# Summing a head's four half sums in one strided VectorE reduce into PSUM, in the mixing stage of a four-stage block on eight cores

## The chip, the cores and the metric

The kernel runs on all 8 cores of one Trainium2 chip, as one program on each core with its own share of the batch and no exchange between them. The metric is the device time in microseconds of the slowest core. Engines are called PE (TensorE), DVE (VectorE), ACT (ScalarE), POOL (GpSimd) and SP (the queue that issues most DMAs).

## What is computed

The input x has 16 sequences of 256 rows by 512 columns; each core has two of them. Four residual steps follow each other: a gated long convolution ("mixing"), a mixture of experts, cross attention, and a second expert layer. The change lies in the first. Per head (32 heads of 8 rows) the reference is:

```python
kv = jnp.einsum('bhil,bhjl->bijhl', k_, v_)        # k_ = v_ = ctx, 8 x 8 products per head and position
y = jnp.fft.irfft(kv_f * kernel_f, n=fft_size)[..., :L]   # causal convolution over l with ssm_kernel[h]
out = y + kv * D[None, None, None, :, None]
out = jnp.einsum('bijhl,bhil->bjhl', out, q_)      # q_ = layernorm(x)
x = x + jnp.tanh(g_xattn[0]) * out
```

As k and v are the same, kv is symmetric in i and j, and only 36 of its 64 products are convolved.

## The kernel before

Positions lie on the 128 partitions (four blocks of 128, `LB`), and the two sequences of the core next to each other. For each head h:

- SP loads a skewed copy of the padded taps (`skew`, 256 KB, a ring of six, refilled when the head six before is convolved), so that the convolution becomes products of Toeplitz blocks.
- GpSimd (`products`, L242 and L244) and ScalarE (`squares`, L303) form the products kv for a group of four heads (`QUAD`).
- TensorE (`convolve`, L385) multiplies them into one of four PSUM banks `psY`. Head h waits for the gating of head h-4.
- VectorE (`gate`, L479, L481, L484) multiplies the result with the queries `qq` into eight slots of `z`: four direct terms and four mirrored terms, each 22 columns wide (`SLOTW`): 16 for the 8 rows of two sequences and 6 (`WRAP` * 2) that wrap around.
- GpSimd (L281) adds slots 0 to 3 and 4 to 7 into the four half sums `zs` (a ring of four: head h waits for `sum_ok` of head h-4).
- VectorE (`sums`, two heads later, `LAG`) adds half sums 0, 1 to 2, 3 into `zq` (L493). Behind the fourth head of a group it adds the two that are left, for all four heads (L499, into `o`), and then the wrapped columns onto the first six (L502, in `o`).
- ScalarE (L357) copies the group's 16 columns per head from `o` to `oc`.
- TensorE (`rows_back`, L397) transposes half of the heads back into PSUM bank `psO`, once after head 20 and once at the end, and VectorE (`add_rows`, L507) adds them to x. Normalised x is then transposed (`turn`, L407) for the next step, the first two tiles into `psQ`, which earlier took the transposed queries.

Every engine works through its own list in the order in which it is written, with semaphores between them; nothing reorders it. VectorE's list is, per head h: `gate(h)`, `sums(h-2)`, and at fixed heads something else: heads 10 to 13 each split a piece of the expert weights (`gu_lo`, L532), head 16 the router's (L536), head 21 `add_rows(0)`, head 22 statistics (L446), head 25 a normalisation (L465). GpSimd's is, per head, the half sum (L281), behind each fourth head the products of the group two later, and behind nine of the heads (`PIECES`) a split of some weights (L256 to L265). ScalarE has, ahead of its first copy L357, the queries (L319), and the four conversions of expert weights `gu_hi` (L341), each of which waits for its DMA; then it copies group by group, with `cr_hi` (L360, waits for a DMA) behind the first two. After mixing all engines meet at a barrier (at about 103 us), and the expert step begins.

Of the kernel before, what the change touches and what calls it, by code (L numbers as in the profile page):

```python
# [9 lines left out]
ACT = mybir.ActivationFunctionType  # L10
# [122 lines left out]
def mix_phase(nc, sem, s, d, m, mrows):  # L133
# [8 lines left out]
    RING = 4  # L142
    LAG = 2
    x, ident, mhalf, th, xn_tiles = m["x"], m["ident"], m["mhalf"], m["th"], None
    zhi, zlo, w_hi, w_lo, cr_hi, cr_lo, r_hi, r_lo = (m[n] for n in ("zhi", "zlo", "w_hi", "w_lo", "cr_hi", "cr_lo", "r_hi", "r_lo"))
# [6 lines left out]
    with ExitStack() as ctx:  # L152
# [8 lines left out]
        qq = sb("qq", [P, LB, MH, 2 * PAIRW])  # L161
        z = sb("z", [P, RING, LB, 8, SLOTW]); zs = sb("zs", [P, RING, LB, 4, SLOTW])
        r_raw = sb("r_raw", [P, LB, NE])
        zq = sb("zq", [P, 2, QUAD, LB, 2, SLOTW]); o = sb("o", [P, 2, QUAD, LB, SLOTW]); oc = sb("oc", [P, LB, MH, PAIRW])
        taps_pad = nc.dram_tensor("taps_pad", (MH, PADW), F32, kind="Internal").ap()
        psY = [ps(f"psY{i}") for i in range(4)]
        psQ = [ps(f"psQ{i}") for i in range(2)]
        psO = [ps(f"psO{i}") for i in range(BC)]
        psZ = psQ + psY[0:2]

# [5 lines left out]
        xn_ok = sem("mix_xn_ok"); qt_ok = sem("qt_ok"); qq_ok = sem("qq_ok"); kv_ok = sem("kv_ok"); sq_ok = sem("sq_ok"); gu0_in = [sem(f"gu0_in{k}") for k in range(LB)]; conv_ok = sem("conv_ok")  # L176
        z_ok = sem("z_ok"); half_ok = sem("half_ok"); sum_ok = sem("sum_ok"); join_ok = sem("join_ok"); fold_ok = sem("fold_ok"); oc_ok = sem("oc_ok"); ot_ok = sem("ot_ok")
        x1_ok = sem("x1_ok"); zt_ok = sem("zt_ok"); cr_in = [sem(f"cr_in{b}") for b in range(BC)]; chi_ok = sem("chi_ok"); w_in = sem("w_in"); whi_ok = sem("whi_ok")
# [112 lines left out]
        def _(act):  # L291
# [57 lines left out]
            for g in range(MH // QUAD):  # L349
                if 2 <= g < MH // QUAD - 2:  # L350
                    squares(g + 2)
                if g == 3:
                    act.wait_ge(s["gulo_ok"], LB)
                    act.dma_start(w_raw, d["w_qkv"]).then_inc(w_in, 16)
                act.wait_ge(fold_ok, g + 1)
                heads = slice(QUAD * g, QUAD * (g + 1))
                act.activation(oc[:, :, heads, :].rearrange("p l h w -> p h l w"), o[:, g % 2, :, :, 0:PAIRW], ACT.Copy).then_inc(oc_ok, 1)  # L357
                if g < BC:
                    act.wait_ge(cr_in[g], 16)
                    act.activation(cr_hi[:, g], cr[:, g], ACT.Copy).then_inc(chi_ok, 1)  # L360
                if g == 4:
                    act.wait_ge(w_in, 16)
                    act.activation(w_hi[:], w_raw, ACT.Copy).then_inc(whi_ok, 1)
                if g == 6:
                    act.wait_ge(s["mrow_out"], 16 * 2)
                    turned(0)
                    turned(1)
# [8 lines left out]
        def _(pe):  # L376
# [13 lines left out]
            def rows_back(k):  # L390
                pe.wait_ge(oc_ok, MH // QUAD // KC * (k + 1))
                heads = oc[:, :, k * HALF:(k + 1) * HALF, :].rearrange("p l h w -> p l (h w)")
                for b in range(BC):
                    if k > 0:
                        pe.wait_ge(x1_ok, BC * (k - 1) + b + 1)
                    for l in range(LB):
                        mm = pe.transpose(psO[b][:, l * P:(l + 1) * P], heads[:, l, b:P * BC:BC], ident[:])  # L397
                    mm.then_inc(ot_ok, 1)
# [14 lines left out]
            for h in range(MH):  # L413
# [5 lines left out]
                if h == HALF + 11:  # L419
                    for n in range(2):  # L420
                        turn(ROWT + n, psZ[n], zt_ok, qq_ok, 2 * ROWT)
            pe.wait_ge(s["clo_ok"], BC * KC)
# [15 lines left out]
        def _(dve):  # L438
# [49 lines left out]
            def sums(h):  # L488
                g, i = divmod(h, QUAD)
                dve.wait_ge(half_ok, h + 1)  # L490
                if i == 0 and g >= 2:
                    dve.wait_ge(join_ok, g - 1)
                dve.tensor_tensor(zq[:, g % 2, i], zs[:, h % RING, :, 0:2, :], zs[:, h % RING, :, 2:4, :], ALU.add).then_inc(sum_ok, 1)  # L493
                if i == QUAD - 1:
                    dve.wait_ge(sum_ok, h + 1)
                    if g >= 2:
                        dve.wait_ge(oc_ok, g - 1)
                    zz = zq[:, g % 2].rearrange("p h l s w -> p (h l) s w")
                    dve.tensor_tensor(o[:, g % 2].rearrange("p h l w -> p (h l) w"), zz[:, :, 0], zz[:, :, 1], ALU.add).then_inc(join_ok, 1)  # L499
                    dve.wait_ge(join_ok, g + 1)  # L500
                    oo = o[:, g % 2].rearrange("p h l w -> p (h l) w")
                    dve.tensor_tensor(oo[:, :, 0:WRAP * BC], oo[:, :, 0:WRAP * BC], oo[:, :, PAIRW:], ALU.add).then_inc(fold_ok, 1)  # L502

            def add_rows(k):
                for b in range(BC):
                    dve.wait_ge(ot_ok, BC * k + b + 1)
                    dve.tensor_tensor(x[:, b * KC + k, :], psO[b][:], x[:, b * KC + k, :], ALU.add).then_inc(x1_ok, 1)  # L507

# [1309 lines left out]
```

## Time and profile before

| | us |
|---|---|
| median of the runs (lowest to highest) | 430.28 (426.75 to 442.4) |
| profiled execution | 428.02 |
| its span on the slowest core (core 7) | 426.0 |
| spans of the eight cores | 417.3 to 426.0 |
| PE / DVE / ACT / POOL busy in the span | 365.6 / 280.4 / 180.5 / 180.5 |

The profile is one execution, on core 7. Span is from the first to the last instruction. A row of the order of time gives the start of an instruction, its duration, and its idle time ahead with what ended it; a start-to-start distance is shorter than a duration, as the end of one instruction overlaps the start of the next. In a window, busy time stands per engine with the number of instructions in brackets.

### The profile page before, as it was taken

The numbers are of one execution on the slowest core, as the hardware profiler recorded it, in microseconds if no ns is written. First come the engines' busy times: TensorE is split into PE (matmuls) and PEld (weight loads), VectorE is DVE, ScalarE is ACT, GpSimd is POOL, SyncE is SP. The second block draws the span as 40 slices with busy tenths as digits, with TensorE's granted clock in tenths as the row PEclk, the third lists the DMA queues.
The fourth block names the chain that finished last, engine by engine and source line by source line (L and its number), as shares of the span: only waits on it lengthen the run. The fifth ranks groups of instructions, "written<-read, shape, count | busy, mean of one in ns | idle before, by whom it ended". The sixth has DMA issues, their size and how long they took to land.

```text
span 426.0 us, 5306 instructions; the slowest of 8 cores (417.3 to 426.0 us)
## 1 busy us (share of the span) xinstructions
PE 365.6 (86%) x1696; PEld 263.6 (62%) x1696; DVE 280.4 (66%) x472; ACT 180.5 (42%) x320; POOL 180.5 (42%) x161
## 2 busy tenths in 40 slices
PE   0596759586999999999999977999989997849896
PEld 0485648474788888888888834654444443247785
DVE  3689998887743637073545678687777761787672
ACT  2252401025422424240341455667766665815370
POOL 4568878944900563031220571001441772372631
PEclk9997988697899999999999988699999998979999
DMA  6999984332294475630051177155556762172231
GB/s 146 177 225 257 231 207 97 77 149 74 83 363 103 119 207 139 200 98 0 15 153 75 45 210 227 49 173 137 133 170 169 167 186 63 25 283 92 107 148 51
DMA packets 25718, 59.95 MB, mean 141 GB/s; under 512 B 4701, under 2 KB 4957, under 8 KB 24919
## 3 DMA queue, kind: packets, MB, share of 16 engines
q1 hardware_dynamic: 23819, 54.79, 45.8%
q10 hardware_dynamic: 1872, 4.82, 3.9%
q8 instruction: 14, 0.23, 0.2%
q14 instruction: 13, 0.11, 0.1%
HBM read 50.23 MB, written 9.08 MB: 139 GB/s over the span
## 4 chain that ended last, share of the span: by engine, by line
PE 59%; DMA 7%; DVE 6%; ACT 2%; issue 1%; SPq 1%; ACTq 0%; DVEq 0%
PE att_psS L1407 7%; PE att_psB L1367 7%; DMA att_qk<-att_mrow 6%; PE att_psO L1326 5%; PE moe_psD L764 4%; PE moe_psD L765 4%; PE moe_psD L766 4%; PE moe_psG L764 3%; PE moe_psU L764 3%; PE moe_psG L765 3%; PE moe_psU L766 3%; PE moe_psU L765 3%; PE moe_psG L766 3%; DVE ffn_gu_lo L1677 1%; PE att_psS L1326 1%
## 5 line engine op out<-in xcount | busy, mean ns | idle before, releaser
L1441 DVE TENSOR_REDUCE att_nmax<-att_psS 128x1 f32<-128x512 f32 x128 | 79.9, 681 | 26.9 <-PE att_psS L1407 26.9
L1307 ACT ACTIVATE att_pt<-att_psB 128x512 f32<-128x512 f32 x128 | 68.9, 596 | 36.8 <-PE att_psB L1367 27.9
L385 PE MATMUL mix_psY<-mix_kv,mix_skew 128*128 128x288 f32 (+3 forms) x256 | 51.9, 364 | 15.2 <-DMA mix_skew<-taps_pad 9.8
L1367 PE MATMUL att_psB<-att_qk 128*128 128x512 f32 x128 | 54.1, 432 | 7.9 <-DMA att_qk<-att_mrow 7.3
L1407 PE MATMUL att_psS<-att_qk 128*128 128x512 f32 x128 | 58.3, 471 | 2.8 <-DMA att_qk<-att_lay 2.1
L385 PEld LDWEIGHTS mix_psY<-mix_kv,mix_skew 128*128 128x128 f32 x256 | 45.9, 216 | 21.5 <-issue 13.4
L667 POOL TENSOR_TENSOR moe_hid<-moe_hid,cwb 128x512 f32<-128x512 f32 x12 | 19.0, 1589 | 76.9 <-DVE moe_hid L892 53.3
L1407 PEld LDWEIGHTS att_psS<-att_qk 128*128 128x128 f32 x128 | 26.1, 205 | 33.0 <-DVE att_nmax L1441 25.1
L892 DVE TENSOR_TENSOR moe_hid<-moe_psU,moe_act_g 128x512 f32<-128x512 f32 x15 | 10.4, 691 | 50.5 <-issue 29.8
L1367 PEld LDWEIGHTS att_psB<-att_qk 128*128 128x128 f32 x128 | 25.3, 200 | 21.9 <-DMA att_qk<-att_mrow 9.2
L281 POOL TENSOR_TENSOR mix_zs<-mix_z 128x352 f32<-128x352 f32 x32 | 31.5, 990 | 16.8 <-DVE mix_z L484 16.7
L723 ACT ACTIVATE moe_act_g<-moe_psG 128x512 f32<-128x512 f32 x15 | 9.0, 599 | 59.9 <-PE moe_psG L766 59.9
L1326 PE MATMUL att_psO<-att_pt,att_va 128*32 128x512 f32 x224 | 29.6, 604 | 0.7 <-ACT att_pt L1307 0.5
L1213 POOL TENSOR_TENSOR att_yo<-att_osb,mbc 128x512 f32<-128x512 f32 x4 | 5.1, 1283 | 47.4 <-ACT att_osb L1266 30.9
L1529 POOL TENSOR_TENSOR ffn_dn_lo<-ffn_dn_raw,ffn_dn_hi 128x512 fp32r<-128x512 f32 x12 | 17.3, 1460 | 13.1 <-ACT ffn_dn_hi L1560 13.1
L493 DVE TENSOR_TENSOR mix_zq<-mix_zs 128x176 f32<-128x176 f32 x32 | 19.8, 624 | 0.0
L357 ACT ACTIVATE mix_oc<-mix_o 128x256 f32<-128x256 f32 x8 | 3.3, 413 | 38.5 <-DVE mix_o L502 38.5
L765 PE MATMUL moe_psD<-moe_dn_lo,moe_h_hi 128*128 128x512 f32 x48 | 19.2, 399 | 0.0
L764 PE MATMUL moe_psD<-moe_dn_hi,moe_h_hi 128*128 128x512 f32 x48 | 18.9, 394 | 0.0
L766 PE MATMUL moe_psD<-moe_dn_hi,moe_h_lo 128*128 128x512 f32 x48 | 18.8, 392 | 0.0
L479 DVE TENSOR_TENSOR mix_z<-mix_psY,mix_qq 128x256 f32<-128x256 f32 x32 | 13.3, 415 | 8.1 <-PE mix_psY L385 6.2
L407 PE MATMUL mix_psQ<-ident,mix_xn 128*128 128x128 f32 x24 | 5.5, 378 | 13.6 <-DVE mix_xn L465 13.6
(281 smaller groups left out, 850.1 us busy)
## 6 DMA issues: line engine op xcount, KB each, us to landing
mix_skew<-taps_pad SPq DMA_DIRECT2D x32, 256.0 KB, 6.1
att_qk<-att_lay SPq DMA_DIRECT2D x31, 208.0 KB
gu_raw<-in_moe_gu SPq DMA_DIRECT2D x4, 1536.0 KB, 7.7
ffn_gu_raw<-in_ffn_gu SPq DMA_DIRECT2D x16, 256.0 KB, 3.9
ffn_gu_raw<-in_ffn_gu SPq DMA_DIRECT2D x8, 512.0 KB, 5.1
moe_dn_raw<-in_moe_dn SPq DMA_DIRECT2D x5, 768.0 KB, 5.2
cwb<-cw_rows SPq DMA_DIRECT2D x12, 256.0 KB
att_lay<-moe_k_hi SPq DMA_DIRECT2D x8, 256.0 KB, 7.3
```

Of the source, the lines that this page charges most:

```text
L281: pool.tensor_tensor(zs[:, h % RING], z[:, h % RING, :, 0:4, :], z[:, h % RING, :, 4:8, :], ALU.add).then_inc(half_ok, 1)
L385: mm = pe.matmul(psY[h % 4][:, lag * PAIRS:LB * PAIRS], skew[:, h % SKEWS, lag * P:(lag + 1) * P], kv[:, g % 2, h % QUAD, 0:LB - lag, :].r ...
L493: dve.tensor_tensor(zq[:, g % 2, i], zs[:, h % RING, :, 0:2, :], zs[:, h % RING, :, 2:4, :], ALU.add).then_inc(sum_ok, 1)
L667: pool.tensor_tensor(hid[:, j % 2, :], hid[:, j % 2, :], cwb[:, u % 2, c, :], ALU.mult).then_inc(hid2_ok, 1)
L764: pe.matmul(o, w_hi, x_hi, start=first, stop=False)
L765: pe.matmul(o, w_hi, x_lo, start=False, stop=False)
L766: return pe.matmul(o, w_lo, x_hi, start=False, stop=last)
L1307: act.activation(pt[:, e % PTS, k, j, :], psB[(8 * e + i) % 3][:], ACT.Exp).then_inc(exp_ok, 1)
L1326: mm = pe.matmul(psOut(g)[2 * HD * h:2 * HD * (h + 1), :], va[:, b, k, h0 + h, :], pt[:, (2 * g + h // 2) % PTS, k, h % 2, :], start=(k == ...
L1367: pe.matmul(psB[n % 3][:], room(e)[:, 1, j, k * P:(k + 1) * P], room(e)[:, 0, j, :], start=True, stop=True).then_inc(b_ok, 1)
L1407: pe.matmul(psS[n % 3][:], room(u)[:, 0, j, k * P:(k + 1) * P], room(u)[:, 1, j, :], start=True, stop=True).then_inc(s_ok, 1)
L1441: dve.tensor_reduce(nmax[:, u % 2, j, k:k + 1], psS[n % 3][:], AX.X, ALU.max, negate=True).then_inc(max_ok, 1)
```

## The change

The four half sums of a head are summed by one `tensor_reduce` with the four slots as its innermost, strided dimension. Its output `o` is no longer in SBUF but in the two banks `psQ`, one for even and one for odd groups. The join of a group (L499) is gone; the wrapped columns (L502) become a reduce of two that reads the bank and writes its six columns straight into `oc`, and ScalarE copies only the ten others. Since `psQ` is taken, the first two tiles turned for the next step go to `psO` (after `add_rows(0)`), and the second `rows_back` goes to `psQ`. The first sum of a group waits for ScalarE's copy of the group two before it (for groups 0 and 1: for the last copy of the queries out of `psQ`); before, the join waited for that copy. The order of the rest is as it was.

```diff
+    SUMS = 4
...
-        zq = sb("zq", [P, 2, QUAD, LB, 2, SLOTW]); o = sb("o", [P, 2, QUAD, LB, SLOTW]); oc = sb("oc", [P, LB, MH, PAIRW])
+        oc = sb("oc", [P, LB, MH, PAIRW])
...
-        psZ = psQ + psY[0:2]
+        psZ = psO + psY[0:2]
+        psBack = (psO, psQ)
+        o = [bank[:, 0:QUAD * LB * SLOTW].rearrange("p (h l w) -> p h l w", h=QUAD, l=LB) for bank in psQ]
...
-                act.activation(oc[:, :, heads, :].rearrange("p l h w -> p h l w"), o[:, g % 2, :, :, 0:PAIRW], ACT.Copy).then_inc(oc_ok, 1)
+                act.activation(oc[:, :, heads, WRAP * BC:].rearrange("p l h w -> p h l w"), o[g % 2][:, :, :, WRAP * BC:PAIRW], ACT.Copy).then_inc(oc_ok, 1)
...
                 pe.wait_ge(oc_ok, MH // QUAD // KC * (k + 1))
+                pe.wait_ge(fold_ok, MH // QUAD // KC * (k + 1))
...
                 for b in range(BC):
-                    if k > 0:
-                        pe.wait_ge(x1_ok, BC * (k - 1) + b + 1)
                     for l in range(LB):
-                        mm = pe.transpose(psO[b][:, l * P:(l + 1) * P], heads[:, l, b:P * BC:BC], ident[:])
+                        mm = pe.transpose(psBack[k][b][:, l * P:(l + 1) * P], heads[:, l, b:P * BC:BC], ident[:])
...
-                        turn(ROWT + n, psZ[n], zt_ok, qq_ok, 2 * ROWT)
+                        turn(ROWT + n, psZ[n], zt_ok, x1_ok, n + 1)
...
                 dve.wait_ge(half_ok, h + 1)
-                if i == 0 and g >= 2:
-                    dve.wait_ge(join_ok, g - 1)
-                dve.tensor_tensor(zq[:, g % 2, i], zs[:, h % RING, :, 0:2, :], zs[:, h % RING, :, 2:4, :], ALU.add).then_inc(sum_ok, 1)
+                if i == 0:
+                    dve.wait_ge(oc_ok, g - 1) if g >= 2 else dve.wait_ge(qq_ok, 2 * ROWT)
+                dve.tensor_reduce(o[g % 2][:, i], zs[:, h % RING].rearrange("p l s w -> p l w s"), AX.X, ALU.add).then_inc(sum_ok, 1)
                 if i == QUAD - 1:
                     dve.wait_ge(sum_ok, h + 1)
-                    if g >= 2:
-                        dve.wait_ge(oc_ok, g - 1)
-                    zz = zq[:, g % 2].rearrange("p h l s w -> p (h l) s w")
-                    dve.tensor_tensor(o[:, g % 2].rearrange("p h l w -> p (h l) w"), zz[:, :, 0], zz[:, :, 1], ALU.add).then_inc(join_ok, 1)
-                    dve.wait_ge(join_ok, g + 1)
-                    oo = o[:, g % 2].rearrange("p h l w -> p (h l) w")
-                    dve.tensor_tensor(oo[:, :, 0:WRAP * BC], oo[:, :, 0:WRAP * BC], oo[:, :, PAIRW:], ALU.add).then_inc(fold_ok, 1)
+                    first = o[g % 2][:, :, :, 0:WRAP * BC]
+                    both = bass.AP(tensor=first.tensor, offset=first.offset, ap=[list(a) for a in first.ap] + [[PAIRW, 2]])
+                    wrapped = oc[:, :, QUAD * g:QUAD * (g + 1), 0:WRAP * BC].rearrange("p l h w -> p h l w")
+                    dve.tensor_reduce(wrapped, both, AX.X, ALU.add).then_inc(fold_ok, 1)
...
-                    dve.tensor_tensor(x[:, b * KC + k, :], psO[b][:], x[:, b * KC + k, :], ALU.add).then_inc(x1_ok, 1)
+                    dve.tensor_tensor(x[:, b * KC + k, :], psBack[k][b][:], x[:, b * KC + k, :], ALU.add).then_inc(x1_ok, 1)
```

VectorE's list, from the sum of head 7 to the first weight split, before (`half_ok` is GpSimd's half sum, `conv_ok` TensorE's convolution, `guhi_ok` ScalarE's conversion):

```order
L493 TENSOR_TENSOR mix_zq<-mix_zs 128x176 [waits half_ok]
L499 TENSOR_TENSOR mix_o<-mix_zq 128x352 [waits sum_ok]
L502 TENSOR_TENSOR mix_o<-mix_o 128x16x6 [waits join_ok]
L479 TENSOR_TENSOR mix_z<-mix_psY,mix_qq 128x4x4x16 [waits half_ok,conv_ok]
L481 TENSOR_TENSOR mix_z<-mix_psY,mix_qq 128x4x3x16
L484 TENSOR_TENSOR mix_z<-mix_psY,mix_qq 128x4x16
L493 TENSOR_TENSOR mix_zq<-mix_zs 128x176 [waits join_ok,half_ok]
L532 TENSOR_TENSOR gu_lo<-gu_raw,gu_hi 128x768 [waits guhi_ok]
```

The same place in the changed list (`oc_ok` is ScalarE's copy of a group):

```order
L495 TENSOR_REDUCE mix_psQ<-mix_zs 128x88 [waits half_ok]
L501 TENSOR_REDUCE mix_oc<-mix_psQ 128x4x4x6 [waits sum_ok]
L481 TENSOR_TENSOR mix_z<-mix_psY,mix_qq 128x4x4x16 [waits half_ok,conv_ok]
L483 TENSOR_TENSOR mix_z<-mix_psY,mix_qq 128x4x3x16
L486 TENSOR_TENSOR mix_z<-mix_psY,mix_qq 128x4x16
L495 TENSOR_REDUCE mix_psQ<-mix_zs 128x88 [waits oc_ok,half_ok]
L531 TENSOR_TENSOR gu_lo<-gu_raw,gu_hi 128x768 [waits guhi_ok]
```

One instruction per group is gone, and the wait for the copy of the group two before stands at the first sum of a group, behind the gating of head 10, where it stood at the join of the fourth.

## Rows read from the trace of the kernel before

**Rows 1.** Windows: length, busy us PE PEld DVE ACT POOL, PE clock, DMA share, GB/s
```profile
20.00:43.00 23.00, 18.91 (x101) 16.88 (x100) 20.04 (x45) 9.50 (x16) 17.00 (x17) 0.88 1.02 241
43.00:54.00 11.00, 7.98 (x44) 6.96 (x42) 10.93 (x19) 3.97 (x8) 9.06 (x7) 0.95 0.92 213
54.00:90.00 36.00, 26.16 (x131) 23.12 (x132) 32.05 (x86) 3.76 (x8) 29.49 (x28) 0.81 0.56 143
...
103.00:426.00 323.00, 299.37 (x1368) 206.60 (x1368) 197.51 (x284) 153.46 (x273) 112.57 (x83) 0.95 0.44 134
```
**Rows 2.** The replaced instructions by tile: durations ns min/median/max, first and last start
```profile
L493 DVE TENSOR_TENSOR mix_zq<-mix_zs x32: 322/343/3135, 23.5 to 92.3; 128x176 f32<-128x176 f32 x32
L499 DVE TENSOR_TENSOR mix_o<-mix_zq x8: 524/1134/1472, 29.5 to 92.7; 128x352 f32<-128x352 f32 x8
L502 DVE TENSOR_TENSOR mix_o<-mix_o x8: 257/259/874, 30.7 to 93.3; 128x96 f32<-128x96 f32 x8
```
**Rows 3.** Order of time: start, duration; the longest sum, and GpSimd in it
```profile
33.54 3.13 DVE L493 TENSOR_TENSOR mix_zq<-mix_zs 128x176 f32<-128x176 f32 x1
...
34.86 1.53 POOL L242 TENSOR_TENSOR mix_kv<-mix_cT 128x768 f32<-128x768 f32 x1
```
**Rows 4.** Order of time: two statistics on VectorE beside GpSimd
```profile
72.51 1.41 POOL L265 TENSOR_TENSOR w_lo<-gu_raw,w_hi 128x512 fp32r<-128x512 f32 x1 [2.02 <-ACT w_hi L363]
...
72.71 1.27 DVE L446 BATCH_NORM_STATS2 mix_stats<-x 128x6 f32<-128x512 f32 x2
```
**Rows 5.** Groups by line: busy us, mean ns, idle before
```profile
L1441 DVE TENSOR_REDUCE att_nmax<-att_psS 128x1 f32<-128x512 f32 x128 | 79.9, 681 | 26.9 <-PE att_psS L1407 26.9
...
L446 DVE BATCH_NORM_STATS2 mix_stats<-x 128x6 f32<-128x512 f32 x8 | 5.2, 681 | 2.3 <-DMA x<-in_x 2.3
...
L860 DVE TENSOR_REDUCE moe_rank<-moe_above 128x32 f32<-128x256 f32 x1 | 0.4, 419 | 0.0
```
**Rows 6.** Order of time: VectorE at sum 0, sum 8, first weight split, head 14
```profile
23.52 0.33 DVE L493 TENSOR_TENSOR mix_zq<-mix_zs 128x176 f32<-128x176 f32 x1
...
41.43 0.33 DVE L493 TENSOR_TENSOR mix_zq<-mix_zs 128x176 f32<-128x176 f32 x1
41.68 1.68 DVE L532 TENSOR_TENSOR gu_lo<-gu_raw,gu_hi 128x768 fp32r<-128x768 f32 x1
...
53.97 0.41 DVE L479 TENSOR_TENSOR mix_z<-mix_psY,mix_qq 128x256 f32<-128x256 f32 x1
```
**Rows 7.** Windows of L493, then L499, then L502 alone: length, DVE busy us (instructions)
```profile
43.00:54.00 11.00, 1.95 (x3) 0.95 0.92 213
54.00:90.00 36.00, 7.22 (x16) 0.81 0.56 143
90.00:103.00 13.00, 1.94 (x4) 0.97 0.09 37
...
43.00:54.00 11.00, 1.14 (x1) 0.95 0.92 213
54.00:90.00 36.00, 4.09 (x4) 0.81 0.56 143
...
43.00:54.00 11.00, 0.87 (x1) 0.95 0.92 213
54.00:90.00 36.00, 2.26 (x4) 0.81 0.56 143
```
**Rows 8.** Order of time on ScalarE: last queries, last weight conversion, first copy
```profile
23.22 1.37 ACT L319 ACTIVATE mix_qq<-mix_psQ,th 128x512 f32<-128x512 f32 x2 [0.35 <-PE mix_psQ L407]
...
42.37 0.84 ACT L341 ACTIVATE gu_hi<-gu_raw 128x768 fp32r<-128x768 f32 x1 [2.25 <-DMA gu_raw<-in_moe_gu]
43.12 0.40 ACT L357 ACTIVATE mix_oc<-mix_o 128x256 f32<-128x256 f32 x1
```
**Rows 9.** Order of time: two normalisations beside GpSimd's work, and two later
```profile
79.69 2.54 DVE L465 TENSOR_SCALAR mix_xn<-x,mix_mv,mix_rstd 128x512 f32<-128x512 f32 x2 [0.30 <-POOL mix_rstd L250]
...
98.54 1.00 DVE L465 TENSOR_SCALAR mix_xn<-x,mix_mv,mix_rstd 128x512 f32<-128x512 f32 x2 [0.23 <-POOL mix_rstd L250]
```

More of the change, by code:

```diff
@@ L161, in mix_phase @@
         qq = sb("qq", [P, LB, MH, 2 * PAIRW])
-        z = sb("z", [P, RING, LB, 8, SLOTW]); zs = sb("zs", [P, RING, LB, 4, SLOTW])
+        z = sb("z", [P, RING, LB, 2 * SUMS, SLOTW]); zs = sb("zs", [P, RING, LB, SUMS, SLOTW])
         r_raw = sb("r_raw", [P, LB, NE])
-        zq = sb("zq", [P, 2, QUAD, LB, 2, SLOTW]); o = sb("o", [P, 2, QUAD, LB, SLOTW]); oc = sb("oc", [P, LB, MH, PAIRW])
+        oc = sb("oc", [P, LB, MH, PAIRW])
         taps_pad = nc.dram_tensor("taps_pad", (MH, PADW), F32, kind="Internal").ap()
@@ L176, in mix_phase @@
         xn_ok = sem("mix_xn_ok"); qt_ok = sem("qt_ok"); qq_ok = sem("qq_ok"); kv_ok = sem("kv_ok"); sq_ok = sem("sq_ok"); gu0_in = [sem(f"gu0_in{k}") for k in range(LB)]; conv_ok = sem("conv_ok")
-        z_ok = sem("z_ok"); half_ok = sem("half_ok"); sum_ok = sem("sum_ok"); join_ok = sem("join_ok"); fold_ok = sem("fold_ok"); oc_ok = sem("oc_ok"); ot_ok = sem("ot_ok")
+        z_ok = sem("z_ok"); half_ok = sem("half_ok"); sum_ok = sem("sum_ok"); fold_ok = sem("fold_ok"); oc_ok = sem("oc_ok"); ot_ok = sem("ot_ok")
         x1_ok = sem("x1_ok"); zt_ok = sem("zt_ok"); cr_in = [sem(f"cr_in{b}") for b in range(BC)]; chi_ok = sem("chi_ok"); w_in = sem("w_in"); whi_ok = sem("whi_ok")
```

## The prediction

> **What bounds the kernel now.** I read the windows by stage first [rows 1]. From 103 us on (323 us) TensorE is busy 299.37 us, and the change touches nothing there: a shift in the mixing stage is handed on to that part whole. Ahead of it, from 54 to 90 us, VectorE is busy 32.05 of 36 us against 26.16 for TensorE, 29.49 for GpSimd and a DMA share of 0.56; from 43 to 54 us it is busy 10.93 of 11. From 20 to 43 us the DMA engines are full (share 1.02). So VectorE sets the pace of the head loop from 43 us on, and before that the DMAs have a say.
>
> Then I read the three instructions that the change replaces [rows 2]: each has a shortest duration far below its longest: L493 0.322 against 3.135 us, L499 0.524 against 1.472, L502 0.257 against 0.874. The order of time shows why [rows 3]: L493 begins at 33.54 and ends at 36.67; GpSimd's products run in it (34.86 to 36.39), and L493 ends 0.28 us after them, about its own 0.322. An instruction of VectorE that reads two SBUF operands waits, already started, until GpSimd lets go. BN_STATS, with one SBUF input, does not: at 72.71 two of them take 1.27 us beside a GpSimd instruction that runs from 72.51 to 73.92 [rows 4], where the mean of all eight is 681 ns [rows 5].
>
> **The change part by part.** *The reduce per head.* L493 (176 sums of two) becomes a reduce of 352 inputs to 88 sums. Uncovered, L493 holds VectorE for 0.25 us from start to start (41.43 to 41.68, [rows 6]). From the shortest L493 to the shortest L499 the duration grows 0.202 us for 176 elements [rows 2], 1.15 ns each. The largest reduce of SBUF in the trace, 256 inputs to 32, takes 419 ns [rows 5], just where that slope puts it (0.322 + 80 x 1.15 ns = 0.414); so the inputs count, whatever the stride. The new one costs 0.25 + 0.20 = 0.45 us, 0.20 more per head. The output is in PSUM, which no VectorE row shows; bounds for one: 0.419 us from the reduce of 256 inputs below, 0.681 us from the reduce of 512 inputs out of PSUM above [rows 5]. I take 0.52 (0.322 + 0.20), nearest to the lower.
>
> *The join and the fold.* L499 goes: 0.524 and a wait of some 0.04 for its result, 0.56 per group of four heads. The fold stays as a reduce of 192 inputs for 96 outputs, 96 x 1.15 ns = 0.11 more. So a group saves 0.45. With four heads at 0.20 more the change costs 0.35 us per group of VectorE's own work; by that alone it would be a loss, 8 x 0.35 = 2.8 us over the stage.
>
> *The waits for GpSimd.* None of the new instructions has two SBUF inputs. What they get rid of, by window [rows 7] against the shortest durations: from 54 to 90 us 7.22 - 16 x 0.322 = 2.07, 4.09 - 4 x 0.524 = 1.99 and 2.26 - 4 x 0.257 = 1.23, together 5.3 us; from 43 to 54 us 1.95 - 0.97, 1.14 - 0.52 and 0.87 - 0.26, together 2.2 us. There is more of it before 43 us, but see the next part.
>
> *The new wait.* The sums of a group now go straight into the bank that ScalarE copies from, so the first sum of group g (not the join behind its fourth) waits for the copy of group g-2. ScalarE gets to its first copy late: it has four conversions of expert weights ahead of it, the last beginning at 42.37 when its DMA has landed, and copies at 43.12 to 43.52 [rows 8]. Sum 8 ran at 41.43 [rows 6]; now it can't start before 43.52, 2.1 us later, however early VectorE gets there. Queued behind it on VectorE are the first gu_lo and the products of heads 11 on, and GpSimd and TensorE follow those. So all that is saved before 43 us is lost in this wait. The DMAs that land the weights share full engines with the skewed taps [rows 1] that TensorE convolves with; nothing brings them sooner. Sum 0 gets a wait as well, for the last copy of the query tiles out of the same banks: that ends at 24.59 [rows 8] and sum 0 began at 23.52 [rows 6]; 1.1 us, lost in the same slack. TensorE's new waits (fold and copy of group 3 or 7, the first additions to x) are on things that are over long before or that it waited for anyway. ScalarE copies 160 instead of 256 elements per group, and only the last copy is on the path: 0.1 us.
>
> *The sum.* 20 to 43 us: the wait takes it all. 43 to 54 us: +2.1 for the wait, -2.2 for GpSimd, +0.15 for three reduces and a group: 0. 54 to 90 us: -5.3 + 16 x 0.20 - 4 x 0.45 = -3.9. 90 to 103 us: four sums, 1.94 against 1.29 uncovered [rows 7], so -0.65 + 0.8 - 0.45 - 0.1 = -0.4. In all -4.3 us. Late next is GpSimd: its 29.49 us from 54 to 90 still fit into 36 - 3.9 = 32.1 us. The profiled execution took 428.02 us (426.0 of span, 2.0 around it), which is the middle of the undisturbed times 426.75 to 430.28; forecast 428.0 - 4.3 = 423.7, say 424 us.
>
> **A rule to weigh.** The row says that a reduce costs per input what an addition costs per output [rows 5]. The Trainium skill (VectorE: DVE Perf Modes, the summary of rules) calls tensor_reduce on a hot path the slowest VectorE operation, to be restructured, which speaks against this change. By it alone the sum would be the +2.8 us above, 431 us; by the rows it is only the smaller of two terms. On the other side the skill (SBUF — State Buffer, "Who interferes with whom") says that on trn2 tensor_reduce never contends with GpSimd, while a tensor_tensor with two SBUF inputs does: by that rule, the first sum stands; the trace agrees in the 3.13 us and in BN_STATS, and shows no strided reduce beside GpSimd.
>
> **The rivals.**
> - *More comes through.* gu_lo and the normalisation keep their two-operand or blocked forms, but meet GpSimd at other moments. The first gu_lo took 1.68 us [rows 6], against 0.322 + 592 x 1.15 ns = 1.00 uncovered: up to 4 x 0.68 = 2.7 us. If the weights land earlier too, the 2.1 us of the new wait go: 424 - 4.8 = 419. For: VectorE stands still ahead of the first of them, so GpSimd has caught up. Against: its products and half sums of heads 11 to 13 come in just then, and the DMAs are full.
> - *The wait decides, and it is slower.* VectorE is not alone: sums wait for GpSimd's half sums two heads behind, GpSimd for VectorE's sums four behind. Where a wait on the port ends, the wait for the half sum may begin, and nothing is given back; then the new wait (2.1 us) and the own work of the six groups left (2.1 us) are all that is left: 432 us. It decides from the point where GpSimd's work fills its window, 32.1 us after 54; it has 29.49, and 2.6 us are left to it. That is near, and speaks for it; that GpSimd is idle for 6.5 of those 36 us now speaks against.
> - *The reduce waits for GpSimd too.* A one-source VectorE operation does in one case: two normalisations, one SBUF input, took 2.54 us from 79.69 where two at 98.54 took 1.00 [rows 9]. Then L493's waits stay (2.07 and 0.98), and those of the join and the fold go: 423.7 + 3.1 = 427.
> - *The reduce is dearer* through its stride or its PSUM output, at the upper bound 0.681: 0.16 more for each of 24 sums after 41 us, 3.9: 427.5 us.
>
> **How the numbers follow.** Forecast 0.58, its own range 421 to 427; more comes through 0.14; the slower case 0.12; the reduce waits 0.09; it is dearer 0.07. The range for 8 in 10 runs from 417, where the first rival also gets the normalisation's 1.5 us [rows 9], to 431, just short of the full price of the slower case. What a measurement can tell from no change is 2%, 8.6 us of 428. Only the first rival with all of its terms, or waits of TensorE that vanish with it, gets there: faster 0.12. The slower case is at +1%, so slower 0.03, and within 2% 0.85.
>
> **What would show it.** In the profile after: the 32 head sums at 0.5 to 0.55 us each with hardly any spread; the folds at 0.35 to 0.4; sum 8 started directly behind ScalarE's first copy at about 43.5 us, VectorE idle for 4 to 5 us ahead of it; the product of head 14 at 54 us as before (53.97, [rows 6]), and the last fold at 89 instead of 93.5; the span from there to the end unchanged at 332 us. I am wrong if the sums show long ones again (the lock is not about the second input), if VectorE waits for GpSimd's half sums for over 3 us after 54, or if sum 8 starts before 42 us.

## The result, and the profile after

The changed kernel takes 424.02 us (median of all 20 runs) against 428.77 us for the kernel before (20 runs); the ratio is 0.9923 with a 95% interval of 0.9901 to 0.9945, so 3.3 us less (2.4 to 4.2), clear of noise and within 2%. The forecast was 424 us and -4.3 us. The total behind it was near, but one of its terms, what a head sum costs more than before, was less than half of what it should have been. In some executions, the profiled ones of e1_forms, e2_early, e3_sbuf and e4_wait among them, some of the cores show a lower clock behind the mixing stage (there 0.86 to 0.88 against 0.95 to 0.97) and take longer, so the ratio and the times of the experiments leave such executions out, no ratio to the kernel before is given beside the experiments, where none of its runs was free of this, and of their profiles the mixing stage alone is read.

The profiled execution took 423.5 us; its slowest core is now core 1 (421.7 us). The spans of all cores:

```profile
core 0: 415.0 us, clock 0.947
core 1: 421.7 us, clock 0.942
core 2: 421.2 us, clock 0.943
core 3: 411.9 us, clock 0.953
core 4: 416.3 us, clock 0.949
core 5: 419.4 us, clock 0.955
core 6: 419.1 us, clock 0.958
core 7: 413.4 us, clock 0.946
```

Their mean is 417.3 us, that of before 422.1: 4.8 us less; the slowest core's span is 4.3 us less (421.7 against 426.0). The new instructions by tile (durations in ns, min/median/max), to be read against [rows 2]:

```profile
L495 DVE TENSOR_REDUCE mix_psQ<-mix_zs x32: 737/754/808, 24.7 to 91.4; 128x88 f32<-128x352 f32 x32
L501 DVE TENSOR_REDUCE mix_oc<-mix_psQ x8: 357/358/359, 29.7 to 92.2; 128x96 f32<-128x192 f32 x8
```

Two things are to be seen. The long ones are gone: the slowest of 32 sums takes 7% more than the median, where L493 went up to 3.135 us. And the shortest is 0.737 us, where I had taken 0.52 with 0.681 as the upper bound. The fold is where it was forecast (0.36 us). In the order of time the sum now runs right beside the kind of GpSimd product that held it up in [rows 3]; two instructions of VectorE, then GpSimd:

```profile
27.51 0.74 DVE L495 TENSOR_REDUCE mix_psQ<-mix_zs 128x88 f32<-128x352 f32 x1
28.18 0.40 DVE L481 TENSOR_TENSOR mix_z<-mix_psY,mix_qq 128x256 f32<-128x256 f32 x1
...
27.16 1.53 POOL L245 TENSOR_TENSOR mix_kv<-mix_cT 128x768 f32<-128x768 f32 x1
```

The new wait, on VectorE and on ScalarE, core 1:

```profile
40.05 0.42 DVE L481 TENSOR_TENSOR mix_z<-mix_psY,mix_qq 128x256 f32<-128x256 f32 x1 [4.08 <-PE mix_psY L388]
...
45.62 0.76 DVE L495 TENSOR_REDUCE mix_psQ<-mix_zs 128x88 f32<-128x352 f32 x1 [4.74 <-ACT mix_oc L360]
46.28 0.95 DVE L531 TENSOR_TENSOR gu_lo<-gu_raw,gu_hi 128x768 fp32r<-128x768 f32 x1
...
55.24 0.41 DVE L481 TENSOR_TENSOR mix_z<-mix_psY,mix_qq 128x256 f32<-128x256 f32 x1
...
92.19 0.36 DVE L501 TENSOR_REDUCE mix_oc<-mix_psQ 128x96 f32<-128x192 f32 x1
...
44.48 0.84 ACT L344 ACTIVATE gu_hi<-gu_raw 128x768 fp32r<-128x768 f32 x1 [4.37 <-DMA gu_raw<-in_moe_gu]
45.23 0.29 ACT L360 ACTIVATE mix_oc<-mix_psQ 128x160 f32<-128x160 f32 x1
```

VectorE is through with head 10 at 40.87 (40.66 + 0.21) and stands until the copy has ended at 45.52. The first weight split behind it finds GpSimd idle and takes 0.95 us, on all eight cores, not 1.68 [rows 6]. Core 7, whose weights landed early, waits only 0.81 us there:

```profile
35.63 0.85 ACT L344 ACTIVATE gu_hi<-gu_raw 128x768 fp32r<-128x768 f32 x1 [0.81 <-DMA gu_raw<-in_moe_gu]
36.38 0.29 ACT L360 ACTIVATE mix_oc<-mix_psQ 128x160 f32<-128x160 f32 x1
...
36.77 0.76 DVE L495 TENSOR_REDUCE mix_psQ<-mix_zs 128x88 f32<-128x352 f32 x1 [0.81 <-ACT mix_oc L360]
```

So sum 8 starts directly behind ScalarE's first copy on every core, but that copy comes at very different times: four of the eight cores start sum 8 before 42 us. In the mean VectorE reaches sum 8 at 38.8 us, 1.8 us sooner than before (40.6), and starts it at 42.1, 1.5 us later.

The last fold of core 7 ends at 82.0 us, that of core 1 at 92.55. As the cores differ by so much, I compare means of the eight cores of a profile from here on. From the order of time of each core: the start of head 14's product, and the end of the last fold, with VectorE's time between them split by instruction (distances from start to start, idle time apart), in us:

| mean of 8 cores | before | change |
|---|---|---|
| head 14 starts | 53.12 | 51.71 |
| head sums (20) | 9.17 | 14.16 |
| joins (5) | 4.50 | 0 |
| folds (5) | 2.28 | 1.46 |
| gating products (18 heads) | 13.20 | 13.20 |
| other work | 7.14 | 6.50 |
| idle, waiting for TensorE | 2.76 | 0.99 |
| idle, waiting for GpSimd | 0.30 | 0 |
| last fold ends | 92.47 | 88.03 |

The sums, joins and folds together hold VectorE for 15.62 us instead of 15.95. That the change was made for this and saved 0.3 us by it, while the stage is 4.4 us shorter, is what the experiments had to clear up. The windows of core 1 stand beside [rows 1]:

```profile
43.00:54.00 11.00, 7.12 (x34) 6.19 (x33) 8.35 (x18) 3.77 (x7) 5.96 (x5) 0.84 0.80 229
54.00:90.00 36.00, 29.15 (x148) 25.77 (x147) 33.88 (x86) 4.67 (x11) 31.68 (x32) 0.86 0.58 164
```

VectorE is still the busiest engine from 54 us on among those of the mixing chain, and GpSimd is close behind (31.68 of 36 us).

### The profile page after: what moved, and what is told of

Read it like the earlier page. It is cut to its first block, busy times and chain, and to the rows that moved or that the text cites. A ratio compares the mean times of both kernels' runs of the same rounds, so it can differ in the third digit from the quotient of the medians.

```text
span 421.7 us, 5295 instructions; the slowest of 8 cores (411.9 to 421.7 us)
## 1 busy us (share of the span) xinstructions
PE 364.3 (86%) x1696; PEld 263.3 (62%) x1696; DVE 273.6 (65%) x464; ACT 178.8 (42%) x320; POOL 177.9 (42%) x161
## 4 chain that ended last, share of the span: by engine, by line
PE 59%; DMA 7%; DVE 6%; SPq 1%; issue 1%; ACT 1%; POOL 0%; ACTq 0%; DVEq 0%
PE att_psS L1406 6%; PE att_psB L1366 6%; DMA att_qk<-att_mrow 6%; PE att_psO L1325 5%; PE moe_psD L764 3%; PE moe_psD L763 3%; PE moe_psD L765 3%; PE moe_psU L763 3%; PE moe_psG L763 3%; PE moe_psU L765 3%; PE moe_psG L764 3%; PE moe_psG L765 3%; PE moe_psU L764 3%; DVE ffn_gu_lo L1676 1%; PE att_psS L1325 1%; DMA att_qk<-att_lay 1%
## 5 line engine op out<-in xcount | busy, mean ns | idle before, releaser
L388 PE MATMUL mix_psY<-mix_kv,mix_skew 128*128 128x288 f32 (+3 forms) x256 | 53.8, 375 | 15.8 <-DMA mix_skew<-taps_pad 12.6
L388 PEld LDWEIGHTS mix_psY<-mix_kv,mix_skew 128*128 128x128 f32 x256 | 47.7, 224 | 22.1 <-issue 14.8
L1366 PE MATMUL att_psB<-att_qk 128*128 128x512 f32 x128 | 52.8, 422 | 5.9 <-DMA att_qk<-att_mrow 5.4
L284 POOL TENSOR_TENSOR mix_zs<-mix_z 128x352 f32<-128x352 f32 x32 | 30.3, 957 | 20.9 <-DVE mix_z L486 20.9
L495 DVE TENSOR_REDUCE mix_psQ<-mix_zs 128x88 f32<-128x352 f32 x32 | 24.0, 757 | 5.8 <-ACT mix_oc L360 4.7
L481 DVE TENSOR_TENSOR mix_z<-mix_psY,mix_qq 128x256 f32<-128x256 f32 x32 | 13.3, 416 | 10.5 <-PE mix_psY L388 8.6
L360 ACT ACTIVATE mix_oc<-mix_psQ 128x160 f32<-128x160 f32 x8 | 2.4, 301 | 35.6 <-DVE mix_oc L501 35.6
L1676 DVE TENSOR_TENSOR ffn_gu_lo<-ffn_gu_raw,ffn_gu_hi 128x1024 fp32r<-128x1024 f32 x12 | 17.0, 1447 | 0.4 <-ACT ffn_gu_hi L1546 0.3
```

The lines of the kernel that those rows point to most:

```text
L284: pool.tensor_tensor(zs[:, h % RING], z[:, h % RING, :, 0:4, :], z[:, h % RING, :, 4:8, :], ALU.add).then_inc(half_ok, 1)
L388: mm = pe.matmul(psY[h % 4][:, lag * PAIRS:LB * PAIRS], skew[:, h % SKEWS, lag * P:(lag + 1) * P], kv[:, g % 2, h % QUAD, 0:LB - lag, :].r ...
L495: dve.tensor_reduce(o[g % 2][:, i], zs[:, h % RING].rearrange("p l s w -> p l w s"), AX.X, ALU.add).then_inc(sum_ok, 1)
L1366: pe.matmul(psB[n % 3][:], room(e)[:, 1, j, k * P:(k + 1) * P], room(e)[:, 0, j, :], start=True, stop=True).then_inc(b_ok, 1)
L1676: dve.tensor_tensor(part("gu_lo", e)[:, k, :], raw("gu", e)[:, k, :], part("gu_hi", e)[:, k, :], ALU.subtract).then_inc(gulo_ok, 1)
```

## The experiments

Theory: an instruction of VectorE with two SBUF inputs waits for GpSimd and the reduce does not; what that gives is in part lost to a reduce that costs 0.23 us more than taken, and to the new wait behind ScalarE's late copy. Rivals: the spread belonged to the old sums' place or output, not to their second input; the reduce is dear because it writes PSUM; the wait costs nothing.

The main measure is the end of the last fold as the mean of the eight cores of one profile. e1_forms and e9_strides (further down) have instructions added only behind the mixing stage, so up to the last fold they are the change again; with e0_change there is one such profile in each of the three groups of runs made together, and the third column gives it. Times are medians (number of runs in brackets).

| kernel | last fold ends (us) | change beside it | time (us) |
|---|---|---|---|
| before | 92.5 | | 428.77 (its own 20 runs) |
| change | 88.0 | | 424.02 (20) |
| change again (e0_change) | 86.6 | | 421.96 (4) |
| before, with the new wait only (e4_wait) | 93.0 | 87.6 | 425.12 (1) |
| change, sums into SBUF (e3_sbuf) | 87.3 | 87.6 | 420.78 (1) |
| change, tiny addition of two inputs (e5_two) | 93.8 | 86.6 | 428.12 (5) |
| change, tiny reduce (e6_one) | 88.7 | 88.0 | 424.46 (1) |
| change, half sums next to each other (e7_inner) | 85.6 | 86.6 | 421.79 (3) |
| change, early copies (e2_early; e10_early) | 85.4; 86.1 | 87.6; 88.0 | -; 422.50 (4) |
| both (e8_both; e11_both) | 84.4; 84.4 | 86.6; 88.0 | 420.76 (4); 422.47 (3) |

**The change again**, beside the variants.

> The changed kernel itself, beside the variants on one chip. Its 20 runs gave 0.9923 of the kernel before; expected 0.990 to 0.995, a last fold at 88 us as the mean of the eight cores (before: 92.5), and the cores whose first copy comes late still the last: where ScalarE's first copy is 1 us later, the last fold should be about 1 us later (after the change), against 0.3 or so in the kernel before.

Measured: last fold 86.6 us. Over the 32 cores of four profiles whose mixing is that of the change up to there or nearly (this one, the first, e1_forms and e3_sbuf) the last fold follows the first copy with a slope of 1.05 (correlation 0.99). Over the eight cores of the kernel before the slope is 0.51 (standard error 0.09), not the 0.3 that I expected; over those of e4_wait, which is that kernel with the wait alone, it is 1.06 (0.07), as in the change. So the wait hands a late copy on in full where half of it came through. But with early copies, where no core's VectorE is shown waiting for ScalarE, the last fold still follows the end of the last conversion with 0.87 (0.13, 16 cores): a core whose DMAs are late is late without the wait too. The slope does not give the price of the wait; e4_wait and the early copies bear on that.

**The second input.** Behind each head sum, a tiny instruction whose result is not used:

```diff
+                dve.tensor_tensor(tiny[:, h], ident[:, 0:8], ident[:, 8:16], ALU.add).then_inc(tiny_ok, 1)       # e5_two
+                dve.tensor_reduce(tiny[:, h, 0:4], ident[:, 0:8].rearrange("p (o i) -> p o i", i=2), AX.X, ALU.add).then_inc(tiny_ok, 1)   # e6_one
```

> The changed kernel, with a tiny addition of two SBUF inputs (8 elements each) behind each of the 32 head sums; its result is not used. Theory (an instruction with two SBUF inputs waits, started, until GpSimd is through with its own): the tiny addition takes 0.15 us at the least but a mean of 0.4 to 0.6, with single ones of 1 to 3 us, and the last fold, as the mean of the cores, goes back from 88 to 91 to 95 us. Rival (the spread came with the old sums' own size or with the SBUF output, not with the second input): 0.15 us each with no spread, and the last fold at 88 + 24 x 0.1 = 90.5 at most.

> The counterpart to the tiny addition of two SBUF inputs: the changed kernel with a tiny reduce behind each head sum, one SBUF input of 8 elements, whose result is not used. Theory (only a second SBUF input waits for GpSimd): 0.15 us each with no spread, and the last fold, as the mean of the cores, at 86.6 to 88 us plus 24 x 0.07 = 1.7, so 88 to 90 us, where the addition of two inputs gave 93.8. Rival (any instruction more on VectorE's list at this place costs what that one cost): 93 to 94 us.

The tile of the tiny instruction, core 0 with two inputs:

```profile
L496 DVE TENSOR_TENSOR mix_tiny<-ident x32: 147/446/2380, 25.1 to 93.9; 128x8 f32<-128x8 f32 x32
```

The longest begins at 34.01 us and ends at 36.39, 0.11 us behind a GpSimd product (34.75 to 36.28):

```profile
34.01 2.38 DVE L496 TENSOR_TENSOR mix_tiny<-ident 128x8 f32<-128x8 f32 x1
34.75 1.53 POOL L245 TENSOR_TENSOR mix_kv<-mix_cT 128x768 f32<-128x768 f32 x1
```

Core 6 with one:

```profile
L496 DVE TENSOR_REDUCE mix_tiny<-ident x32: 139/151/171, 26.5 to 91.2; 128x4 f32<-128x8 f32 x32
```

Both take some 0.15 us at the least. With two SBUF inputs the median is three times that and the longest 2.38 us, and the last fold goes from 86.6 to 93.8 us, later than in the kernel before; with one there is no spread and the fold comes at 88.7, against 88.0 beside it. Eight elements are enough, so it is not the size; and both stand at the same place of the list and write SBUF. The two differ in the kind of instruction as well, an addition against a reduce, but that is not it: the gating products are of the kind of the addition, with one input in PSUM and one in SBUF, run beside the same GpSimd work, and show no spread (core 0 of e5_two):

```profile
L481 DVE TENSOR_TENSOR mix_z<-mix_psY,mix_qq x32: 405/411/425, 18.7 to 90.7; 128x256 f32<-128x256 f32 x32
```

It is the second SBUF input that waits. In VectorE's time from head 14 on, 20 tiny additions hold it for 8.31 us, the tiny reduces for 1.78. The theory stands, and its rival falls.

**Why the reduce is dear.** Forms of instruction behind the last mixing instruction, with GpSimd idle.

> The changed kernel, with ten forms of VectorE instruction added behind its last mixing instruction, when GpSimd and ScalarE are idle; three of each (one of the addition into PSUM), 352 inputs per partition unless said. In the changed kernel the head sum takes 0.754 us where 0.52 was forecast. Theory A, the write into PSUM is dear: the same strided reduce takes 0.75 into PSUM and 0.52 into SBUF, the contiguous reduce 0.75 into PSUM and 0.52 into SBUF, and the addition of 352 into PSUM is above its 0.524 in SBUF as well. Theory B, the stride is dear (four slots 88 bytes apart, read in turn): strided 0.75 into either memory, contiguous 0.52 into either. Theory C, each result of a sum of four costs time of its own (88 results): 0.75 in all four, and the reduce to 11 results takes 0.52. The one pair that a slope of inputs alone can't give is whichever differs.

Groups by line (busy us, mean ns; three of each, one of L561), the destination mix_psQ in PSUM and mix_bs in SBUF. L555 and L556 read four slots 22 elements apart, L566 four 88 apart, all others contiguously:

```profile
L555 DVE TENSOR_REDUCE mix_psQ<-mix_zs 128x88 f32<-128x352 f32 x3 | 2.2, 747 | 0.0
L566 DVE TENSOR_REDUCE mix_bs<-mix_zs 128x88 f32<-128x352 f32 x3 | 2.2, 738 | 0.0
L556 DVE TENSOR_REDUCE mix_bs<-mix_zs 128x88 f32<-128x352 f32 x3 | 2.2, 735 | 0.0
L565 DVE TENSOR_REDUCE mix_psQ<-mix_zs 128x11 f32<-128x352 f32 x3 | 1.5, 516 | 0.0
L558 DVE TENSOR_REDUCE mix_psQ<-mix_zs 128x88 f32<-128x352 f32 x3 | 1.5, 516 | 0.0
L562 DVE TENSOR_TENSOR mix_bs<-mix_zs 128x352 f32<-128x352 f32 x3 | 1.5, 514 | 0.0
...
L559 DVE TENSOR_REDUCE mix_bs<-mix_zs 128x88 f32<-128x352 f32 x3 | 1.5, 509 | 0.0
L564 DVE TENSOR_REDUCE mix_bs<-mix_zs 128x11 f32<-128x352 f32 x3 | 1.5, 507 | 0.0
L561 DVE TENSOR_TENSOR mix_psQ<-mix_zs 128x352 f32<-128x352 f32 x1 | 0.5, 521 | 0.0
```

Theory B, the stride. Contiguous, a reduce of 352 inputs takes 0.51 us, close to the 0.52 that I had worked out; PSUM as destination costs 0.01 us; the stride costs 0.23 us in either. With the sums sent into SBUF and all else as in the change:

```diff
-        o = [bank[:, 0:QUAD * LB * SLOTW].rearrange("p (h l w) -> p h l w", h=QUAD, l=LB) for bank in psQ]
+        osb = sb("osb", [P, 2, QUAD, LB, SLOTW])
+        o = [osb[:, n] for n in range(2)]
```

> The changed kernel, but the sums go into SBUF (two buffers as before) instead of the two PSUM banks; waits and order are as in the change. Theory A (the PSUM write is dear): a sum takes 0.52 us, VectorE does 24 x 0.23 = 5.5 us less after the stall, and the ratio to before is 0.980 to 0.987. Theories B and C (stride or results): 0.75 us as in the change and the ratio 0.990 to 0.994. In either case no long ones: the spread comes from a second SBUF input, not from where the result goes.

```profile
L496 DVE TENSOR_REDUCE mix_osb<-mix_zs x32: 730/746/808, 25.3 to 89.5; 128x88 f32<-128x352 f32 x32
```

The same duration and the same lack of spread (core 2); last fold 87.3 us against 87.6 beside it, within what the change itself spans (86.6 to 88.0). The PSUM bank of the change is neither its price nor its gain. More strides, sizes and operands:

> The changed kernel, with ten more forms behind its last mixing instruction, 352 inputs each, three of each: reduces of four whose inputs lie 2, 4, 8, 16, 22 and 64 elements apart; of two (176 results) and of eight (44 results) 22 apart; one of four 22 apart out of PSUM; and an addition with its first input 22 apart. Known: 0.51 us contiguous, 0.74 at 22 and 88 elements apart out of SBUF. Theory A, any stride in SBUF costs the same 0.23: 0.74 from 2 elements on. Theory B, the cost comes once neighbours no longer share a stretch of memory: 0.51 at 2 to 4, rising to 0.74 at 8 or 16. The price follows inputs or results: with it by inputs, sums of two and of eight take 0.74; with it by results or runs, 176 results take more (0.97) and 44 less (0.63). Out of PSUM 0.51 to 0.53, as the fold (192 inputs, strided, 0.358) had no surcharge. The addition with one strided input as the reduce, 0.74, if the price is that of reading.

L555 to L560 are reduces of four, 2, 4, 8, 16, 22 and 64 elements apart; at 22 apart L561 sums two, L562 eight, L563 four out of PSUM, and L564 is an addition with one such input. In these forms each output begins one element further on than the one before:

```profile
L559 DVE TENSOR_REDUCE mix_bs<-mix_z 128x88 f32<-128x352 f32 x3 | 2.2, 738 | 0.0
L557 DVE TENSOR_REDUCE mix_bs<-mix_z 128x88 f32<-128x352 f32 x3 | 2.2, 736 | 0.0
L560 DVE TENSOR_REDUCE mix_bs<-mix_z 128x88 f32<-128x352 f32 x3 | 2.2, 736 | 0.0
L564 DVE TENSOR_TENSOR mix_bs<-mix_z 128x352 f32<-128x352 f32 x3 | 2.2, 734 | 0.0
L558 DVE TENSOR_REDUCE mix_bs<-mix_z 128x88 f32<-128x352 f32 x3 | 2.2, 733 | 0.0
L562 DVE TENSOR_REDUCE mix_bs<-mix_z 128x44 f32<-128x352 f32 x3 | 2.2, 731 | 0.0
L556 DVE TENSOR_REDUCE mix_bs<-mix_z 128x88 f32<-128x352 f32 x3 | 2.1, 705 | 0.0
L563 DVE TENSOR_REDUCE mix_bs<-mix_psQ 128x88 f32<-128x352 f32 x3 | 1.5, 514 | 0.0
L561 DVE TENSOR_REDUCE mix_bs<-mix_z 128x176 f32<-128x352 f32 x3 | 1.5, 508 | 0.0
L555 DVE TENSOR_REDUCE mix_bs<-mix_z 128x88 f32<-128x352 f32 x3 | 1.5, 507 | 0.0
```

Theory B again, with an edge that I had not expected: 2 elements apart is free, 4 apart costs 0.20 us, 8 and more 0.23; out of PSUM, at 22 apart, it is free; sums of two at 22 apart are free as well, sums of eight pay the same 0.23 as sums of four. So it is a price of reading SBUF, for an addition too, that neither the number of results nor the distance beyond 8 changes. Which access pattern inside the memory makes it so these runs don't tell.

**Half sums next to each other.** GpSimd takes the stride, in what it writes:

```diff
-zs = sb("zs", [P, RING, LB, SUMS, SLOTW])
+zs = sb("zs", [P, RING, LB, SLOTW, SUMS])
...
-pool.tensor_tensor(zs[:, h % RING], z[:, h % RING, :, 0:4, :], z[:, h % RING, :, 4:8, :], ALU.add)
+pool.tensor_tensor(zs[:, h % RING].rearrange("p l w s -> p l s w"), z[:, h % RING, :, 0:4, :], z[:, h % RING, :, 4:8, :], ALU.add)
...
-zs[:, h % RING].rearrange("p l s w -> p l w s"), AX.X
+zs[:, h % RING], AX.X
```

> The changed kernel, but GpSimd writes the four half sums of a column next to each other, so that the reduce reads them without a stride. The measured forms gave 0.51 to 0.52 us for 352 contiguous inputs and 0.74 strided, in either memory. Theory: a head sum takes 0.52 us, and as VectorE is the bound after the stall, most of 21 x 0.23 = 4.8 us comes off: last fold (mean of the cores) at 84 to 86 us, ratio 0.983 to 0.988. Against it: GpSimd's half sum writes with a stride now; if that costs it as much per element, 0.95 becomes 1.2 us, GpSimd is the bound and nothing is won (87 to 90 us).

The head sum by tile, GpSimd's half sum by line, and VectorE's wait, core 7:

```profile
L495 DVE TENSOR_REDUCE mix_psQ<-mix_zs x32: 509/518/529, 25.3 to 87.4; 128x88 f32<-128x352 f32 x32
```
```profile
L284 POOL TENSOR_TENSOR mix_zs<-mix_z 128x352 f32<-128x352 f32 x32 | 30.6, 968 | 16.6 <-DVE mix_z L486 16.4
```
```profile
DVE mix_psQ L495 <- POOL mix_zs L284: 3.7, 5, 1.8
```

The sum is at 0.52 us and GpSimd's half sum costs what it did (0.968 us; 0.958 in the change beside it), so the strided write is free there. From head 14 on the sums hold VectorE for 9.55 us instead of 14.17 in the change beside it (e0_change), 4.6 less. But next to nothing of that comes through: from the start of head 14 to the last fold it is 36.2 us against 36.3. VectorE now waits 2.95 us for GpSimd, 2.45 of it for half sums, and 2.19 for TensorE (0 and 0.97 in e0_change). GpSimd was next, as the forecast had it, and TensorE with it. Of the 1.0 us by which the last fold comes sooner, 0.9 are there at head 14 already (49.4 against 50.3 us).

**The new wait**, put alone into the kernel before:

```diff
                 if i == 0 and g >= 2:
                     dve.wait_ge(join_ok, g - 1)
+                    dve.wait_ge(oc_ok, g - 1)
```

> The kernel before with nothing changed but the wait: the first sum of a group waits for the copy of the group two before, as in the change. Theory: sum 8 moves from 41.4 us to behind ScalarE's first copy at 43.5 to 45.6, VectorE idle 1 to 4 us ahead of it, and the time is 1 to 3 us above the kernel before (ratio 1.002 to 1.007). Rival: the heads behind it had slack against the DMAs, so the wait costs nothing: 0.998 to 1.002.

The wait is there, 3.9 us on core 2 and 1.7 us in the mean:

```profile
DVE mix_zq L494 <- ACT mix_oc L357: 3.9, 1, 3.9
```

The last fold ends at 93.0 us in the mean, 0.5 later than before, less than two profiles of one kernel differ (88.0 and 86.6): no loss is resolved in the mean, and its time can't be compared. The splits behind the stall get shorter (5.56 us for four against 6.30), which gives part of it back. The loss that I expected, 1 to 3 us, may be there on the core that comes last (96.09 against 94.25 us), as the slope of 1.06 would have it; one profile of each does not show it. Against it, the wait taken away from the change, by copying ahead of the conversions:

```diff
             for k in range(LB):
+                if k in (0, LB - 1):
+                    copy_out(k // (LB - 1))
                 act.wait_ge(gu0_in[k], 16)
...
-                act.wait_ge(fold_ok, g + 1)
...
+                if g >= 2:
+                    copy_out(g)
```

> The changed kernel, but ScalarE copies groups 0 and 1 ahead of the first and the fourth conversion of expert weights instead of behind all four. Theory: the new wait of sum 8 (4.74 us idle ahead of it in the profile) is ScalarE's order and nothing else; it goes, VectorE does the first weight splits in it, and head 14 comes 2 to 4 us sooner; ratio to before 0.983 to 0.988 where the change alone has 0.992. Rival: the taps' DMA, for which TensorE waits until 47.1 us for head 13, bounds that stretch anyway; then VectorE waits for TensorE instead, and the ratio stays at 0.990 to 0.993.

> ScalarE's two copies ahead of its conversions, again, beside the next one on the same chip. Expected: last fold (mean of the cores) 85 to 86 us, the slowest core at 417 to 419 us of span, 2 to 3 below the change (420.5 in its undisturbed runs).

The first copy moves from 41.7 us to 31.3 and 31.7, and VectorE's list of waits on core 4, the slowest of the second run, has none for it; what is left there:

```profile
DVE mix_z L488 <- PE mix_psY L395: 7.9, 5, 3.0
PE mix_psY L395 <- DMA mix_skew<-taps_pad: 6.6, 2, 5.2
```

The last fold ends at 85.4 and 86.1 us, 2.3 and 1.9 us sooner than in the change beside each, where some 3 us of idle went. Part of the rest goes to weight splits that meet GpSimd again (5.07 and 5.17 us for four, 4.38 in the change); that the taps for which TensorE waits bound what remains is read from the list, not tested. In time no gain is resolved, 422.50 against 421.96 and 424.02 us. The expected 2 to 3 us less did not show.

**Both edits.**

> The two edits together: ScalarE's first two copies ahead of its weight conversions (alone: last fold 85.4 us where the change has 88.0), and the half sums next to each other. If both are on the path and independent, 85.4 - 4.8 = 81 us for the last fold and a ratio of 0.970 to 0.980; if GpSimd or TensorE takes over (GpSimd is busy for 31.7 of the 36 us from 54 to 90 in the changed kernel), 83 to 85 us and 0.980 to 0.985.

> Early copies and half sums next to each other, again. The first time the last fold came at 84.4 us, where 81 was expected of two independent gains: GpSimd's half sums were waited for, 4.0 us. Expected again: 84 to 85 us, and 0.5 to 1.5 us less time than with the early copies alone.

The last fold ends at 84.4 us both times, 2.3 and 3.5 us sooner than in the change beside each: the case in which GpSimd or TensorE takes over, not the 81 us of two independent gains. Beside the change the time was 420.76 against 421.96 us, four runs each, 1.2 us less; the second time it was 422.47 (3) against 422.50 (4) of the early copies alone, where 0.5 to 1.5 less was expected. It is the shortest mixing stage of all versions; that it is the fastest kernel is not shown.

## Why the forecast was right, step by step

- **VectorE sets the pace after 43 us:** right. It is at 33.88 of 36 us from 54 on.
- **The second input waits for GpSimd, the reduce does not:** right, shown by the tiny instructions. The Trainium skill (SBUF — State Buffer, "Who interferes with whom") says both of trn2, and the traces agree: 2.38 against 0.17 us as the longest of 32.
- **The reduce costs 0.45 us from start to start:** this is the step that failed. It costs 0.67 (28.18 - 27.51), and 0.71 in the mean of the 20 sums from head 14 on. 0.754 us in duration is above the upper bound that I took from a contiguous reduce of 512. I read the 419 ns of a contiguous reduce of 256 and wrote "whatever the stride"; no row of before had a reduce with one in SBUF. That the inputs count, not the results, is right for contiguous ones (0.507 to 0.509 us for 11 and for 88 results). So the rival of a dearer reduce was right in its term, of 0.23 where it had 0.16 for each.
- **The waits that go, 5.3 us from 54 to 90 us and 0.65 behind:** undersized. I subtracted shortest durations in a window of one core. From head 14 to the last fold the old sums, joins and folds held VectorE for 15.95 us, where 20 x 0.25 + 5 x 0.56 + 5 x 0.18 = 8.7 would be uncovered: 7.2 us of waiting, 1.3 more than in the sum. At 20 x 0.45 + 5 x 0.29 = 10.5 us the change would have saved 5.5; at 0.71 for a sum it saved 0.3.
- **Waits of other engines:** not in the sum. TensorE waited for by VectorE went from 2.76 to 0.99 us, and the router split, statistics, normalisation and their wait for GpSimd gave 0.9 (of it 0.3 the wait, 0.3 the router split). With the 0.3 this makes 3.0 us from head 14 on, where the sum had 4.3. That idle time for TensorE shrinks is measured; that evenly spaced sums do it, as gating is no longer held back in bursts behind a 3 us wait, is only argued.
- **The new wait takes all that is saved before 43 us, and 43 to 54 comes to nothing:** the first half held, the second did not. VectorE stands idle for 3.3 us in the mean and 4.7 on the slowest core, and sum 8 starts 1.5 us later than before in the mean (42.1 against 40.6; 2.1 were forecast). But head 14 starts 1.4 us sooner, so 2.9 us are gained between the two. The four weight splits gave 1.9 of them (6.30 to 4.38), which I had only in a rival (2.7).
- **What would show me wrong:** no long sums and no wait for half sums after 54 us, as forecast. The third sign, sum 8 before 42 us, did show, on four cores (36.77 us on core 7). It was written from the one core of [rows 8]; where the weights land early the copy is early, and sum 8 starts behind it all the same. So it speaks against the 43.5 us, not against the wait.
- **The slowest core and the part behind the mixing stage:** I had core 7's last fold go from 93.5 to 89 us and the rest stay at 332. The mean of the cores did so: 92.5 to 88.0, the rest 329.6 and 329.2 us. The core that was slowest did not: core 1, with the latest copy, ends its last fold at 92.55, only 1.0 us before core 7 of before, and then needs 329.2 us where core 7 needed 332.5. Why the rest takes some cores longer than others was not looked into.
- **Late next is GpSimd:** right, by the half sums next to each other, where TensorE is waited for nearly as long.

The total came out near because a term that was too cheap (14.16 us for 20 sums where 20 x 0.45 = 9.0 was reckoned, 5.2 us) and gains left out (1.9 from the splits, 1.8 from TensorE, 0.9 from the other work, 1.3 more of waiting for GpSimd: 5.9) are of like size. The mechanism was right, that the total was near is luck.

## What to carry to other kernels

In this kernel an instruction of VectorE with two SBUF inputs beside a busy GpSimd pays for GpSimd's instructions, whatever its own size; look at the longest against the shortest duration of one line, and add up distances from start to start, not durations. A reduce reads one operand and escapes it, but lay its inputs next to each other and let the engine that writes them take the stride (here VectorE's sums got 4.6 us shorter by it, and the stage behind head 14 only 0.1, as GpSimd and TensorE were next). When a buffer gets one more reader early in an engine's list, look up when that reader comes to it: the wait moved three heads forward and landed behind four DMAs.

## What was unexpected of the hardware

- An SBUF operand of VectorE read with four or eight elements in turn that lie 4 to 64 apart costs 0.20 to 0.23 us more on 352 fp32 elements (0.507 to 0.705 and 0.73 to 0.74); 2 apart, two in turn 22 apart, or out of PSUM 22 apart it is free (0.507, 0.508, 0.514).
- Writing 88 or 352 results into PSUM instead of SBUF costs 0.01 us (0.516 against 0.509, 0.521 against 0.514).
- A write by GpSimd of 352 elements that lie 4 apart costs hardly more than a contiguous one (0.968 and 0.958 us).
- An addition of 8 elements of two SBUF inputs took up to 2.38 us beside GpSimd.
